# K regrouped by row blocks, evictions, heads, biases and low halves reordered, and a last regroup from three queues

**Trace summary.** The page is one execution under the profiler, slowest core; times in us unless marked ns, Lnnn a source line. Parts: engine busy times, 40 slices in busy tenths (PEclk is TensorE's granted clock), DMA queues, the critical chain, the costliest instruction groups (busy, mean ns, idle before and its releaser), DMA issues. The chain is left out here.

```text
span 177.1 us, 5053 instructions; the slowest of 8 cores (173.8 to 177.1 us)
## 1 busy us (share of the span) xinstructions
PE 156.6 (88%) x2082; PEld 127.4 (72%) x2082; DVE 116.4 (66%) x211; ACT 91.1 (51%) x161; POOL 91.3 (52%) x104
## 2 busy tenths in 40 slices
PE   7999769999999996799994789996489998999693
PEld 5888658986888874778773477775267776888692
DVE  1000198992289697995925899977999997417252
ACT  3113836927636947868536628548346579003210
POOL 8268092000004329898298906998807761794000
PEclk9999996999999999999999999999999999999999
DMA  4899993022316974077974089751903650326444
GB/s 130 232 329 327 307 312 117 4 65 61 118 60 181 161 194 106 19 236 154 246 232 89 17 243 226 193 131 36 273 20 107 170 146 0 76 59 189 161 171 177
DMA packets 16486, 26.92 MB, mean 152 GB/s; under 512 B 2608, under 2 KB 6960, under 8 KB 16464
## 3 DMA queue, kind: packets, MB, share of 16 engines
q1 hardware_dynamic: 15504, 25.03, 50.1%
q0 software_dynamic: 960, 1.57, 3.7%
HBM read 10.87 MB, written 7.34 MB: 103 GB/s over the span
## 5 line engine op out<-in xcount | busy, mean ns | idle before, releaser
L427 PE MATMUL ps_p<-split,wo 128*128 128x512 f32 (+1 forms) x168 | 37.6, 372 | 7.1 <-DVE split L722 5.5
L915 POOL TENSOR_TENSOR weights<-ex,inv 128x512 f32<-128x512 f32 x16 | 16.8, 1059 | 42.2 <-DVE inv L801 27.8
L427 PEld LDWEIGHTS ps_p<-split,wo 128*128 128x128 f32 x168 | 27.3, 188 | 15.5 <-issue 6.5
L427 PE MATMUL ps_p<-split,wk 128*128 128x512 f32 x144 | 36.1, 401 | 0.0
L427 PEld LDWEIGHTS ps_p<-split,wk 128*128 128x128 f32 x144 | 26.3, 188 | 7.1 <-ACT ks L587 1.0
L617 ACT ACTIVATE pt<-weights 32x512 f32<-32x512 f32 x32 | 20.2, 631 | 12.8 <-DVE weights L810 12.5
L722 DVE SCALAR_TENSOR_TENSOR split<-oc,style,split 128x512 fp32r<-128x512 f32 (+1 forms) x20 | 16.2, 873 | 10.9 <-ACT split L536 10.9
L606 ACT ACTIVATE ex<-ex 128x512 f32<-128x512 f32 x16 | 10.1, 633 | 22.6 <-DVE ex L784 22.6
L440 PE MATMUL ps_s<-kd,kt 128*32 128x128 f32 x512 | 15.6, 274 | 6.2 <-DMA kd<-kt 6.2
L440 PEld LDWEIGHTS ps_s<-kd,kt 128*32 128x32 f32 x512 | 13.5, 110 | 9.4 <-DMA kd<-kt 7.6
L536 ACT ACTIVATE split<-oc,style 128x512 fp32r<-128x512 f32 (+1 forms) x20 | 11.1, 628 | 14.4 <-DMA oc<-ot 14.3
(11 more groups left out here) (84 smaller groups left out, 230.0 us busy)
## 6 DMA issues: line engine op xcount, KB each, us to landing
kd<-kt SPq DMA_DIRECT2D x32, 128.0 KB, 2.5
out<-xs SPq DMA_DIRECT2D x16, 256.0 KB, 2.5
xs<-in_x SPq DMA_DIRECT2D x3, 1024.0 KB, 16.6
k_scratch<-ks SPq DMA_DIRECT2D x6, 512.0 KB, 3.9
kt_in<-k_scratch SPq DMA_DIRECT2D x12, 256.0 KB, 6.1
oc<-ot SPq DMA_DIRECT2D x30, 64.0 KB, 2.4
oc<-ot POOLq DMA_DIRECT2D x18, 64.0 KB, 2.5
ks<-in_k_w_t SPq DMA_DIRECT2D x4, 256.0 KB, 7.0
```

Of the source, the lines that this page charges most:

```text
L427: last = nc.tensor.matmul(bank, w[:, a, i, P * c:P * c + P], moving, start=(i == 0 and a == d), stop=(i == C - 1 and a == 1))
L915: nc.gpsimd.tensor_tensor(prob[:, r, :].rearrange("p (n j) -> p n j", j=H), ex[:, r, :].rearrange("p (n j) -> p n j", j=H), inv[:, r, :].u ...
```

**Starting point.**

| | before |
|---|---|
| time, median of 3 runs (range) | 179.78 us (179.24 to 180.28) |
| profiled execution: its own time / span of its slowest core | 178.95 us / 177.1 us |
| spans of the 8 cores | 173.8 to 177.1 us |
| mean granted TensorE clock, cores | 0.971 to 0.990 |
| TensorE matmul busy | 156.6 us (88%) |
| VectorE / ScalarE / GpSimd busy | 116.4 (66%) / 91.1 (51%) / 91.3 us (52%) |

**Computes.**

```python
def modulated_linear(x, s, aff_w, aff_b, w, b):
    style = s @ aff_w.T + aff_b
    w_mod = w[None, :, :] * style[:, None, :]
    demod = jax.lax.rsqrt(jnp.sum(w_mod * w_mod, axis=2) + EPS)
    w_mod = w_mod * demod[:, :, None]
    return jnp.einsum('bni,boi->bno', x, w_mod) + b

B, N, F = x.shape              # 32, 512, 512; H = 16 heads of D = 32
kx = modulated_linear(x, s, k_aff_w, k_aff_b, k_w, k_b).reshape(B, N, H, D)
q = k = v = kx
scores = jnp.einsum('bnhd,bnjd->bnhj', q, k) / math.sqrt(D)   # among the heads of one token
A = softmax(scores, axis=-1)
out = jnp.einsum('bnhj,bnjd->bnhd', A, v).reshape(B, N, F)
return x + modulated_linear(out, s, o_aff_w, o_aff_b, o_w, o_b)
```

**Modification.**

- The load of regrouped K is cut by row block `hh` (each DMA writes all 128 partitions, four heads) and no longer by token group (each wrote 32 partitions); K is stored as three blocks and then one, and some of SyncE's stores stand behind the diagonal DMAs.
- `heads_together` runs at the end of rounds 0 (four units), 2, 3, 4 and 5 (two each).
- ScalarE evicts the round's second K projection ahead of its spreads, and adds the output bias of elements 1 to 3; GpSimd adds that of element 0 alone, in round 1.
- The low halves of an output operand move behind the first shift of the next round; in rounds 4 and 6 attention stands ahead of the first projection on TensorE.
- GpSimd issues 8 of 16 DMAs of a regroup of outputs (6 before); the two last regroups are issued from SyncE, ScalarE and GpSimd, with no stores between them.
- The second warm-up has 5 matmuls (9 before).

```diff
...
+HEADS = {0: [4, 5, 6, 7], 2: [8, 9], 3: [10, 11], 4: [12, 13], 5: [14, 15]}
+BIASES = {4: 1, 6: 2}
+AV_FIRST = (4, 6)
 def in_other_bank(p):
...
             max_ready shifted exp_ready sum_ready inv_ready inv_masked
-            prob_ready turned pt_act pt_dve pt_pool vs_ready av_ps ot_ready x_biased o_out stored""".split()
+            prob_ready turned pt_act pt_dve pt_pool vs_ready av_ps ot_ready x0_biased x_biased o_out stored""".split()
         s = {name: ctx.enter_context(nc.semaphore(name)) for name in names}
...
         oc_pool = sems("oc_pool", B + 1)
+        oc_act = sems("oc_act", 2)
...
         REGROUP = [(hh, g) for g in range(G) for hh in range(HC)]
-        OF_POOL = [hg for n, hg in enumerate(REGROUP) if n in (3, 6, 9, 11, 13, 15)]
+        OF_POOL = [hg for n, hg in enumerate(REGROUP) if n % 2]
         OF_SP = [hg for hg in REGROUP if hg not in OF_POOL]
+        LAST_OF_SP, LAST_OF_ACT, LAST_OF_POOL = REGROUP[0::3], REGROUP[1::3], REGROUP[2::3]
+        K_STORES = [slice(0, C - 1), slice(C - 1, C)]
...
         def k_store(eng, b, n):
-            blocks = slice(2 * n, 2 * n + 2)
+            blocks = K_STORES[n]
             return eng.dma_start(k_scratch[b][:, :, blocks, :], ks[:, :, blocks, :])
-        def kt_load(eng, b, g):
-            src = k_scratch[b].rearrange("(hh d) g c t -> d hh g (c t)", d=D)
-            dst = kt_in[32 * g:32 * g + 32, :, :].rearrange("p (hh c) t -> p hh (c t)", c=C)
-            return eng.dma_start(dst, src[:, :, g, :])
+        def kt_load(eng, b, hh):
+            src = k_scratch[b][D * hh:D * hh + D, :, :, :].rearrange("d g c t -> g d (c t)")
+            return eng.dma_start(kt_in[:, C * hh:C * hh + C, :].rearrange("p c t -> p (c t)"), src)
...
-                sp.wait_ge(s["proj_out"], C * (b - 1) + 2 * n + 2)
+                sp.wait_ge(s["proj_out"], C * (b - 1) + K_STORES[n].stop)
                 k_store(sp, b, n).then_inc(k_stored[b], DMA)
...
                     sp.wait_ge(s["kt_ready"], Q * (b - 1))
-                for g in range(G):
-                    kt_load(sp, b, g).then_inc(kt_landed[b], DMA)
+                for hh in range(HC):
+                    kt_load(sp, b, hh).then_inc(kt_landed[b], DMA)
...
                     sp.wait_ge(s["split_lo"], C * (2 * B - 2))
-                for hh, g in OF_SP:
+                for hh, g in LAST_OF_SP:
                     oc_last_dma(sp, half, hh, g).then_inc(oc_landed[B - 1 + half], DMA)
...
             regroup_k(1)
+            diagonal(2)
             keep_k(2, 0)
-            diagonal(2)
             keep_k(2, 1)
...
             regroup_out(0)
+            diagonal(4)
             keep_k(3, 0)
-            diagonal(4)
             keep_k(3, 1)
...
             regroup_last(0)
+            regroup_last(1)
             for c in range(2, C):
                 store(1, c)
-            regroup_last(1)
             for b in range(2, B):
...
             style_k(ps_v[:, 0, :], 0)
-            warm_up(ps_s[:, 1, :], 9)
+            warm_up(ps_s[:, 1, :], 5)
             first_keys(0, 0)
...
                 values(2 * r + 1)
+                if r in AV_FIRST:
+                    attention(2 * r - 2)
+                    attention(2 * r - 1)
                 projection(FILLS[r][0])
-                if r > 0:
+                if r > 0 and r not in AV_FIRST:
                     attention(2 * r - 2)
...
                     slot_free("o", b)
-                act.wait_ge(oc_landed[b + half], len(OF_SP) * DMA)
-                act.wait_ge(oc_pool[b + half], len(OF_POOL) * DMA)
+                act.wait_ge(oc_landed[b + half], len(LAST_OF_SP) * DMA)
+                act.wait_ge(oc_pool[b + half], len(LAST_OF_POOL) * DMA)
+                act.wait_ge(oc_act[half], len(LAST_OF_ACT) * DMA)
                 for i in range(C):
...
                 last.then_inc(s["kt_act"], 1)
+            def regroup_last(half):
+                act.wait_ge(s["ot_ready"], NQ - 2 + 2 * half)
+                if half == 0:
+                    act.wait_ge(s["split_lo"], C * (2 * B - 2))
+                for hh, g in LAST_OF_ACT:
+                    oc_last_dma(act, half, hh, g).then_inc(oc_act[half], DMA)
...
                                      scale=demod_ko[:, c, b:b + 1]).then_inc(s["proj_out"], 1)
+            def add_bias(b, c):
+                rows = xs[:, b, c, :]
+                act.wait_ge(s["split_lo"], C * b)
+                nc.scalar.activation(rows, rows, ACT.Identity,
+                                     bias=consts[:, BIAS_O + c:BIAS_O + c + 1]).then_inc(s["x_biased"], 1)
...
                     attention_out(q1 - 2)
+                if FILLS[r][1] < FIRST_O:
+                    project_out(FILLS[r][1])
+                if r in BIASES:
+                    for c in range(2):
+                        add_bias(BIASES[r], c)
                 spread(q0)
                 spread(q1)
+                if r in BIASES:
+                    for c in range(2, C):
+                        add_bias(BIASES[r], c)
                 if r in SPLITS:
...
                             split_out(b, i)
-                if FILLS[r][1] < FIRST_O:
-                    project_out(FILLS[r][1])
...
             attention_out(NQ - 1)
+            for half in range(2):
+                regroup_last(half)
+            for c in range(C):
+                add_bias(B - 1, c)
             split_last_out(0)
...
                 dve.wait_ge(s["proj_ps"], p + 1)
-                dve.wait_ge(s["x_biased"], C * b + c + 1)
+                if b == 0:
+                    dve.wait_ge(s["x0_biased"], c + 1)
+                else:
+                    dve.wait_ge(s["x_biased"], C * (b - 1) + c + 1)
                 nc.vector.scalar_tensor_tensor(out=rows, in0=bank, scalar=demod_o[:, c, b:b + 1], in1=rows,
...
                 shift(q0)
+                if SPLITS.get(r - 1, ("k", 0))[0] == "o":
+                    for i in range(C):
+                        split_low(*SPLITS[r - 1], i)
                 maxima(q1)
...
                     finish(FILLS[r][0])
-                if r in SPLITS:
+                if r == 0:
                     for i in range(C):
                         split_low(*SPLITS[r], i)
+            for i in range(C):
+                split_low(*SPLITS[ROUNDS - 1], i)
             for p in range(AFTER - 1, AFTER + 2):
...
                 if k == 0:
-                    pool.wait_ge(kt_landed[b], G * DMA)
+                    pool.wait_ge(kt_landed[b], HC * DMA)
                 pool.wait_ge(s["v_ps"], q - Q + 1)
...
                     pool.wait_ge(s["split_lo"], C * (2 * B - 2))
-                for hh, g in OF_POOL:
+                for hh, g in LAST_OF_POOL:
                     oc_last_dma(pool, half, hh, g).then_inc(oc_pool[B - 1 + half], DMA)
-            def add_bias(b, c):
-                rows = xs[:, b, c, :]
-                pool.wait_ge(s["pt_pool"], Q * b + Q)
-                if b == 0:
-                    pool.wait_ge(s["proj_ps"], C)
-                else:
-                    pool.wait_ge(s["split_lo"], C * b)
+            def add_first_bias(c):
+                rows = xs[:, 0, c, :]
+                pool.wait_ge(s["proj_ps"], C)
                 nc.gpsimd.tensor_tensor(rows, rows, consts[:, BIAS_O + c:BIAS_O + c + 1].to_broadcast([P, N]),
-                                        ALU.add).then_inc(s["x_biased"], 1)
+                                        ALU.add).then_inc(s["x0_biased"], 1)
...
                     pool.wait_ge(s["pt_pool"], 2 * r)
-                if r % 2 and r + 2 < ROUNDS:
-                    heads_together(2 * r + 4)
-                    heads_together(2 * r + 5)
                 normalize(2 * r)
...
                 spread(2 * r + 1)
-                if r == 7:
-                    regroup_last(0)
+                pool.wait_ge(s["pt_pool"], 2 * r + 2)
+                for q in HEADS.get(r, []):
+                    heads_together(q)
                 if r in (2, 4, 6):
                     regroup_out(r // 2 - 1)
-                if r % 2 == 0 and r + 2 < ROUNDS:
-                    pool.wait_ge(s["pt_pool"], 2 * r + 2)
-                    heads_together(2 * r + 4)
-                    heads_together(2 * r + 5)
-                if r % 2:
+                if r == 1:
                     for c in range(C):
-                        add_bias(r // 2, c)
-            regroup_last(1)
+                        add_first_bias(c)
+            for half in range(2):
+                regroup_last(half)
...
```

**Outcome.** Slower: a run takes 6.0% more time than it did.

| | before | after |
|---|---|---|
| time, median | 179.51 us (179.23 to 180.28, 4 runs) | 191.9 us (189.94 to 198.17, 4 runs) |
| ratio, 95% interval | | 1.0597 (1.0524 to 1.067) |
| profiled execution: own time / span of its slowest core | 178.95 / 177.1 us | 190.76 / 189.0 us |
| spans of the 8 cores | 173.8 to 177.1 us | 182.9 to 189.0 us |
| mean granted TensorE clock, cores | 0.971 to 0.990 | 0.909 to 0.952 |

The change made the kernel 6% slower. The ratio rests on the runs of 190.76 and 189.94 us and leaves out those in which one die ran at a lower clock than the other, 193.04 and 198.17 us among them. The page after, slowest core: busy tenths in 40 slices, then groups (busy us, mean ns | idle before them, what ended it).

A forecast was written before the change was run, and what follows sets the result against it. TensorE was taken to bound the kernel, busy 156.6 of 177.1 us. Diagonal blocks 5, low halves 3 and tail 1 sum to 9 us, taken as 8.5 since some gaps reopen: 171.3 us, range 168 to 176 us.

The forecast's parts named there:

- the first term: TensorE's waits for K's diagonal blocks: faster loads and two head copies moved behind the normalization remove 5 of 6.2 us.
- The low halves: TensorE's seven waits for low halves, 5.5 us: biases moved to ScalarE and attention run ahead give back 3 us.
- The tail: Last half's 1.57 us operand wait: three issue queues remove it, ScalarE's work delays the half before 0.5 us; 1 us net.
- The way to the other side: ScalarE limits each round, about 1 us in each of eight, and shorter warm-up costs clock: 181 us; slower 0.05.

**Why the prediction was wrong.**

The forecast was 171.3 us from 179.8, and the kernel took 191.9. **The main cause: each load of regrouped K keeps only about 4 of the 16 DMA engines busy.** Its source has four token groups as slowest dimension. The loads use 0.26 of the engines' time at about 100 GB/s, K lands 12 us behind the last issue (7.4 us before), and TensorE waits 18.2 us for the diagonal blocks that are built from it, where it waited 6.2. The edit of the loads put into the old kernel alone cost 10.7% (199.1 us); taken out of the new kernel it left 176.2 us, 2.3% under the old; and with the loads kept by row block, but the scratch laid out so that 128 rows are one dimension, the new kernel took 175.5 us.

- **The step that failed** is the first term: loads "that write all 128 partitions, instead of 32 each, should land some microseconds sooner", and with that 5 of 6.2 us of waits removed. It looked at the target's partitions alone and never at the order of the source's dimensions, which the diff shows: "g d (c t)" begins with 4, where the old one, "d hh (c t)" for its token group, begins with 32. Whether writing 128 partitions is faster by itself stays open: with the scratch laid out anew a load landed 3.6 us after its issue and not 6.1, but there its source is also one contiguous stretch and no longer rows 8 KB apart. The Trainium skill, page "DMA: Bandwidth & Descriptors", section "Rules for kernel authors", warns of just this, that an outermost dimension smaller than 16 confines a DMA to at most that many engines; the trace agrees (0.26 of 16 engines is 4.2).
- **The same term was also too large without that fault.** With the loads of the old form and all else of the change, the waits for diagonal blocks were 5.3 to 8.7 us over the cores and not fewer than the old 4.0 to 6.2 us. At the first of the three waits nothing had moved: four head copies stand ahead of the next normalization in both kernels. At the other two, the traces say why moving two of four copies behind the normalization did not help: the first copy waits for K to come back from memory. In that kernel GpSimd idled 8.0 to 12.9 us over the cores for the landing (before, 6.9 to 8.9 us ahead of its head copies, of which the trace names the landing for 4.0 to 5.7), so K's way through memory, and not the work queued on GpSimd, set when the copies could start. No run put the head copies back alone, so this is read from traces. Without this term the forecast's own sum gives back 4 us, and that kernel gave back 2.3%, or 4 us; the closeness is partly luck, for the low halves gave more than forecast and the clock, below, took some of it.
- **The low halves**: forecast 3 us. Right in kind and larger: four took 2.73 to 2.91 us where, beside the biases on GpSimd, they took 5.06, and TensorE's waits for them fell from 5.5 to 1.1 us (with the old loads 1.0 to 1.3 us over the cores, from 4.1 to 5.5). Neither the biases nor the new order of low halves and attention was taken back alone, so their shares rest on the traces. The Trainium skill, page "SBUF — State Buffer", section "SBUF: two separate sides", says that a VectorE instruction with two SBUF inputs and a GpSimd instruction that reads SBUF hold one port pair in turn; the trace agrees, with four biases of GpSimd taking 4.93 us beside the four low halves of 5.06 us, and 4.03 to 4.04 us in the rounds without such low halves.
- **The tail**: forecast 1 us net. With the old loads, from the first projection of element 2 to the end it was 26.6 us (147.8 to 174.4) where it had been 28.0 (149.1 to 177.1), 1.4 us less. The wait ahead of the last half is gone, and one of 0.5 us stands ahead of the half before it, where ScalarE spends 6.3 us on its ten issues and 2.6 us on four biases. Right in size.
- **A cost that was not in the sum**: behind a long hole TensorE's clock is lower. After the 6.7 us wait the granted clock was 0.50, its lower level of 1.2 GHz, and 64 score matmuls took 3.64 us where they take 1.95 (windows and timeline after):

```profile
78.20:82.00 3.80, 3.71 (x65) 3.10 (x66) 2.52 (x6) 2.20 (x5) 3.33 (x5) 0.50 0.67 234
```

```profile
78.29 3.64 PE L448 MATMUL ps_s<-kd,kt 128*32 128x128 f32 x64 [6.68 <-DMA kd<-kt]
```

  All three rounds behind a hole show 3.64 us, 5.1 us together (3.19 to 3.64 us each over all cores). Shorter waits did the same at times: in the kernel before, five of the eight cores took 2.85 to 3.48 us for these matmuls behind waits of 2.24 to 2.84 us, and the other cores 1.95 us behind waits of up to 2.64. With the 12.0 us of added waits that makes 17 us, less some 5 us that low halves and tail gave back: about 12 us, and the span of the slowest core grew by 11.9. The sum is rough: the slowest core is not the same one in both kernels, and the one after also reached its first scores 2.2 us later (52.4 against 50.2 us), after its clock had fallen early; most cores did not.
- **The way to the other side** that was named, ScalarE as the link of each round together with the shorter warm-up, was not it: with the old loads the same ScalarE program and warm-up ran in 176.2 us, and going back to the long warm-up there brought no gain (177.6 us, intervals overlapping).

**What to carry to other kernels.**

Before costing a DMA, write down the slowest dimension of both sides: the load whose source began with 4 kept a quarter of the engines busy although it wrote 128 partitions, and moved 100 GB/s where the other forms moved 205 to 312. If the wanted order has a small outer dimension, either keep the form that has a large one (here 176.2 us), or lay the scratch out so that the small dimension merges with the next, and pay on the store side, with DMAs whose slowest dimension stays large (here 32; 175.5 us, no clear difference). And when a chain goes through memory, moving work away from an engine at its far end won nothing here while that engine idled for the landing.

**What the runs showed of the hardware.**

- Same bytes, same 2 KB rows, same 128 partitions: 100 GB/s at a DMA share of 0.26 with a source that begins with 4, 312 GB/s at 0.97 with one that begins with 128 (and is read from end to end). From the end of the last issue to GpSimd's first head copy it took 12.0 us and 3.6 us, and 7.4 us in the kernel before, whose loads write 32 partitions each.
- On the slowest core each of three TensorE waits (6.7, 6.4 and 5.2 us) was followed by 64 score matmuls in 3.64 us, 1.87 times their 1.95 us; the granted clock behind the first was 0.50. In the kernel before, and in the changed one with the old loads, the same matmuls took anything from 1.95 to 3.54 us behind waits of 2.1 to 2.9 us.
- An issue of the last regroup costs ScalarE 0.61 us, SyncE 0.59 us and GpSimd 0.50 us (medians).
